# A squeeze-and-expand convolution block: one product per output row pair in three of four steps, the lower band's planes on GpSimd, a quarter of the statistics on ScalarE

## The edit

`FOUR` becomes (0, 1, 2): step 0 also makes its SUM product once and gets a `base` on VectorE. The first expand-1x1 tile of an image moves from the odd to the even banks and ahead of the first DIFF product. GpSimd makes the lower band's planes of the next image at the end of a period (`combine_lower`); VectorE makes those of the upper band alone. ScalarE sums channel chunk 0 and its squares (`statistic`: two passes per band, 128x1568 each, written over the `planes` buffer, the sums by accumulation), and VectorE turns the sums into mean and variance (`channel_sums`) instead of eight `bn_stats` and one aggregation. The matmul of the group means moves behind the UPPER product of step 2, that of the spread behind tile 6. The first image's period is arranged anew in VectorE: the next image's upper-band statistics come before its first planes. The orders in ScalarE, GpSimd, VectorE and the load queue follow.

```diff
-    FOUR = (1, 2)
+    FOUR = (0, 1, 2)
...
-    E1_IN_EVEN, E1_IN_ODD = (2, 4), (0,)
+    E1_IN_EVEN = (0, 2, 4)
... TensorE
             def period(m, k, has_next, has_second):
                 i, b = m * PER_LOOP + k, k % 2
+                tile1(i, 0)
                 diff_plane(i, 0)
-                tile1(i, 0)
-                upper_rows(i, 0)
-                lower_rows_sum(i, 0)
+                sum_plane(i, 0)
+                upper_plane(i, 0)
                 tile1(i, 1)
-                lower_rows(i, 0)
+                lower_plane(i, 0)
...
                 sum_plane(i, 2)
-                if has_next:
-                    group_means(i + 1)
                 tile1(i, 5)
                 upper_plane(i, 2)
                 if has_next:
+                    group_means(i + 1)
+                tile1(i, 6)
+                if has_next:
                     group_spread(i + 1)
-                tile1(i, 6)
                 lower_plane(i, 2)
... ScalarE
+            def statistic(i, b, g, n):
+                act.wait_ge(landed[b][g][0], (i - b) * 8 + 16)
+                if (g, n) == (0, 0):
+                    wait(act, channels_done, i * CHANNEL_STEPS)
+                wait(act, act_sums_done, ACT_SUMS * i + 2 * g + n)
+                nowhere = planes[:, :, :, :].rearrange("p (h n) r c -> p h (n r c)", h=HALVES)
+                act.activation(nowhere, x_block(b, g, 0), (ACT.Identity, ACT.Square)[n], bias=images[b][:, 0, 0, 0:1],
+                               scale=-1.0, accum_out=act_sums[:, g, n:n + 1]).then_inc(act_sums_done, 1)
...
                 store1(i, b, 0, 0)
+                if has_next:
+                    act.wait_ge(p_low_done, i * SUBS + SUBS)
+                    statistic(i + 1, 1 - b, 1, 0)
+                    statistic(i + 1, 1 - b, 1, 1)
                 relu1(i, 3)
...
+                if has_next:
+                    unload_squeeze(i + 1, 0)
+                if has_second:
+                    statistic(i + 2, b, 0, 0)
+                store1(i, b, 1, 1)
                 if has_next:
                     unload_squeeze(i + 1, 1)
-                store1(i, b, 1, 1)
+                if has_second:
+                    statistic(i + 2, b, 0, 1)
... GpSimd
+            def combine_lower(i, group):
+                pool.wait_ge(p_low_done, i * SUBS + group + 1)
+                if group == 0:
+                    own = band_pairs(1)
+                    pool.wait_ge(rows_done, i * QUARTERS + QUARTERS)
+                    pool.tensor_tensor(planes[:, SUM, :, :], own[:, :, 1, :], own[:, :, 0, :], ALU.add)
+                    pool.tensor_tensor(planes[:, DIFF, :, :], own[:, :, 1, :], own[:, :, 0, :],
+                                       ALU.subtract).then_inc(planes_done, 1)
+                else:
+                    pool.tensor_tensor(planes[:, UPPER:LOWER + 1, :, :].rearrange("p t r c -> p r t c"),
+                                       band_pairs(1, -1), band_pairs(1, 1), ALU.subtract).then_inc(planes_done, 1)
...
                 if has_next:
                     s_split_low(i + 1, 0)
+                    combine_lower(i + 1, 0)
+                    combine_lower(i + 1, 1)
                 finish3(m, k, 3, 0)
... VectorE
+            def channel_sums(i, b):
+                count = HALVES * HROWS * W
+                wait(dve, mean_done, i)
+                dve.wait_ge(act_sums_done, ACT_SUMS * (i + 1))
+                dve.tensor_reduce(act_sum, act_sums[:, :, :].rearrange("p g n -> p n g"), AXIS.X,
+                                  ALU.add).then_inc(act_sum_step, 1)
+                dve.wait_ge(act_sum_step, 2 * i + 1)
+                dve.tensor_scalar(act_part, act_sum[:, 0:1], 1.0 / count, act_sum[:, 0:1], ALU.mult,
+                                  ALU.mult).then_inc(act_sum_step, 1)
+                dve.tensor_scalar(mean_var[:, 0, 0:1], act_sum[:, 0:1], -1.0 / count, images[b][:, 0, 0, 0:1], ALU.mult,
+                                  ALU.add).then_inc(channels_done, 1)
+                dve.wait_ge(act_sum_step, 2 * i + 2)
+                dve.tensor_scalar(mean_var[:, 0, 1:2], act_sum[:, 1:2], act_part, 1.0 / count, ALU.subtract,
+                                  ALU.mult).then_inc(channels_done, 1)
...
+            def planes_free(i, later):
+                dve.wait_ge(act_sums_done, ACT_SUMS * (i + 1) + 2 * later)
... VectorE's period
-                combine(i, 1, 0)
-                combine(i, 1, 1)
-                if first:
-                    for g, c in ((0, 2), (0, 0), (0, 3), (0, 1), (1, 2)):
-                        statistics(1, 1, g, c)
+                if k == 0:
+                    statistics(1, 1, 1, 2)
+                if has_next:
+                    statistics(i + 1, 1 - b, 1, 1)
+                base(m, k, 0)
+                add_even(m, k, 0)
                 low(i, 1, 0)
-                add_even(m, k, 0)
+                add_odd(m, k, 0)
                 low(i, 1, 1)
-                if has_next:
-                    statistics(i + 1, 1 - b, 1, 0)
...
+                    statistics(i + 1, 1 - b, 1, 3)
+                    pieces_wait(i + 1, 0)
+                    channel_sums(i + 1, 1 - b)
+                    channel_statistics((3,))
+
+                base(m, k, 2)
+                if has_next:
                     norm_means(i + 1)
-
-                base(m, k, 2)
-                if has_next:
                     norm_variance(i + 1)
                     norm_weights(i + 1)
+                add_even(m, k, 2)
+                if has_next:
                     norm_bias(i + 1)
-                add_even(m, k, 2)
                 add_odd(m, k, 2)
...
-                    combine(i + 1, 0, 0)
-                    combine(i + 1, 0, 1)
+                    planes_free(i + 1, has_second)
+                    combine_upper(i + 1, 0)
+                    combine_upper(i + 1, 1)
... VectorE, before the first period
+            for c in (1, 2, 3):
+                statistics(1, 1, 0, c, c == 1)
+            planes_free(0, True)
+            combine_upper(0, 0)
+            combine_upper(0, 1)
```

More of the change, by code:

```diff
@@ L20 @@
 NORM_STEPS = 13
+ACT_SUMS = 4
 PLANES = 4
@@ L42, in fire_kernel @@
     E1S = QUARTERS * MC
+    CHANNEL_STEPS = KC + 1
     assert 2 * S == P and C == 2 * E and MC == 2 and KS == 3
@@ L98, in fire_kernel @@
         pieces = sb("pieces", [P, KC, HALVES * QUARTERS, STATS_WIDTH])
+        act_sums = sb("act_sums", [P, BANDS, 2])
         mean_var = sb("mean_var", [P, KC, 2])
@@ L112, in e1_banks @@
         def e1_banks(j):
-            return even_banks if j in E1_IN_EVEN else odd_banks if j in E1_IN_ODD else shared_banks
+            return even_banks if j in E1_IN_EVEN else shared_banks
         mean_ps = sq_banks[1][:, QC:QC + 2 * KC].rearrange("p (k t) -> p k t", t=2)
@@ L117, in fire_kernel @@
         shift_ps = sq_banks[1][:, QC + 3 * KC:QC + 3 * KC + 1]
+        act_sum = sq_banks[1][:, QC + 3 * KC + 1:QC + 3 * KC + 3]
+        act_part = sq_banks[1][:, QC + 3 * KC + 3:QC + 3 * KC + 4]
         norm_ps = sq_banks[1][:, QC + 3 * KC + 4:QC + 9 * KC + 4].rearrange("p (n k) -> p n k", k=KC)
@@ L138, in band_rows, with band_pairs @@
             return rows[:, g * BROWS + 1:(g + 1) * BROWS + 1, :].rearrange("p r c -> p (r c)")
+        def band_pairs(g, off=0):
+            begin = g * BROWS + 1 + off
+            return rows[:, begin:begin + BROWS, :].rearrange("p (r t) c -> p r t c", t=2)
         def x_block(b, g, k):
@@ L153, in fire_kernel @@
         channels_done = sem("channels_done")
+        act_sums_done = sem("act_sums_done")
+        act_sum_step = sem("act_sum_step")
         mean_done = sem("mean_done")
@@ L240, in period @@
                                 sp.wait_ge(e1_stored[b][g][c], (i - b) * 8 + 16)
+                                load(i + 2, b, g, c)
                             sp.wait_ge(e3_out, 2 * (i * SUBS + g * MC + c + 1))
                             load(i + 2, b, g, MC + c)
-                            if g == 0:
-                                load(i + 2, b, g, c)
             images_run(sp, period)
@@ L269, in group_means @@
             def group_means(i):
-                pe.wait_ge(channels_done, i * KC + KC)
+                pe.wait_ge(channels_done, i * CHANNEL_STEPS + CHANNEL_STEPS)
                 wait(pe, rows_done, i * QUARTERS)
@@ L308, in tile1 @@
                 if banks is even_banks:
-                    pe.wait_ge(even_added, i * SUBS + SUB_OF_E1[j])
-                elif banks is odd_banks:
-                    wait(pe, odd_added, i * SUBS + SUB_OF_E1[j])
+                    wait(pe, even_added, i * SUBS + SUB_OF_E1[j])
                 else:
@@ L337, in lower_rows_sum @@
                 wait(pe, odd_added, i * SUBS + s)
-                pe.wait_ge(e1_relu, i * E1S + 1)
                 plane(odd_banks, s // MC, SUM, s % MC, True, False)
@@ L476, in period @@
                 i, b = m * PER_LOOP + k, k % 2
+                relu1(i, 0)
                 if k > 0:
@@ L479, in period @@
```

(115 more changed lines are left out.)

2 lines of the change are left out of this document (removed).

## The program it belongs to

```python
def _L0_conv_ref(x, squeeze_w, squeeze_b, expand1x1_w, expand1x1_b, expand3x3_w, expand3x3_b):
    s = relu(einsum('oc,nchw->nohw', squeeze_w, x) + squeeze_b[None, :, None, None])
    e1 = relu(einsum('oc,nchw->nohw', expand1x1_w, s) + expand1x1_b[None, :, None, None])
    e3 = conv_general_dilated(s, expand3x3_w, window_strides=(1, 1), padding=((1, 1), (1, 1)))
    e3 = relu(e3 + expand3x3_b[None, :, None, None])
    return concatenate([e1, e3], axis=1)

def _gn(v, G=32, eps=1e-5):          # per group of 16 channels
    return (g - mean(g)) / sqrt(var(g) + eps)

x = x + _L0_conv_ref(_gn(x), ...)
```

## Where the time went without the edit

| | |
|---|---|
| time, median of 3 | 1540.14 us (1539.99 to 1544.46) |
| profiled execution: its own time / its span | 1542.65 us / 1540.8 us |
| TensorE matmul busy | 1490.6 us, 97% |
| TensorE weight load busy | 1247.9 us, 81% |
| VectorE busy | 1236.4 us, 80% |
| ScalarE busy | 816.9 us, 53% |
| GpSimd busy | 1134.4 us, 74% |
| granted TensorE clock, mean | 0.994 of full speed |
| chain that ended last, by engine | PE 91%, GpSimd 2%, VectorE 2%, DMA 2% |
| HBM traffic | 207.03 MB read, 205.52 MB written, 268 GB/s |

### One profiled run, no edit

One profiled execution on the slowest core, in us unless ns is written; L12 is line 12 of the kernel. 1 busy time (PEld: TensorE's weight loads), 2 busy tenths in 40 slices (PEclk: granted clock), 3 DMA queues, 4 the chain that ended last, 5 costly groups with the idle time before them and its releaser, 6 DMA issues.

```text
span 1540.8 us, 38179 instructions
## 1 busy us (share of the span) xinstructions
PE 1490.6 (97%) x14592; PEld 1247.9 (81%) x14592; DVE 1236.4 (80%) x2277; ACT 816.9 (53%) x1062; POOL 1134.4 (74%) x589
## 2 busy tenths in 40 slices
PE   2799999999999999999999999999999999999997
PEld 1688889888889888889888889888889887888886
DVE  7787887887888888887887888888888887878852
ACT  1455555555555555555555555555555554555554
POOL 3477787777787777787777887777887776877777
PEclk9899999999999999999999999999999999999999
DMA  9377877778877777877788877778877788777734
GB/s 311 125 280 286 309 271 258 268 278 293 305 266 267 265 281 293 302 266 265 267 283 294 295 257 275 269 288 294 290 263 268 269 293 294 276 251 262 277 141 178
DMA packets 140614, 415.07 MB, mean 269 GB/s; under 512 B 8592, under 2 KB 8976, under 8 KB 140432
## 3 DMA queue, kind: packets, MB, share of 16 engines
q1 hardware_dynamic: 70800, 207.05, 40.1%
q10 hardware_dynamic: 69632, 205.54, 34.8%
HBM read 207.03 MB, written 205.52 MB: 268 GB/s over the span
## 4 chain that ended last, share of the span: by engine, by line
PE 91%; POOL 2%; DVE 2%; DMA 2%; issue 1%; SPq 1%; ACT 1%; POOLq 0%; ACTq 0%; DVEq 0%
PE odd L298 26%; PE squeeze L264 21%; PE even L298 19%; PE shared L298 13%; PE shared L319 6%; PE even L319 2%; PE odd L319 1%; PE squeeze L282 1%; POOL stage L567 1%; DMA image<-expand_w_dram 1%; DVE pieces L618 1%; POOL image L559 1%; DMA image<-x_dram 1%; PE squeeze L272 1%; PE squeeze L276 1%
## 5 line engine op out<-in xcount | busy, mean ns | idle before, releaser
L567 POOL TENSOR_TENSOR stage<-stage,image 128x784 f32<-128x784 f32 x256 | 515.6, 2014 | 287.9 <-ACT stage L461 287.9
L618 DVE BATCH_NORM_STATS2 pieces<-image 128x6 f32<-128x392 f32 x1024 | 497.0, 552 | 26.6 <-DMA image<-x_dram 26.0
L559 POOL TENSOR_TENSOR image<-e_kept,image 128x784 f32<-128x784 f32 x256 | 501.6, 1974 | 7.2 <-ACT e_kept L453 7.2
L461 ACT ACTIVATE stage<-stage,e_bias 128x784 f32<-128x784 f32 x256 | 243.2, 951 | 218.2 <-DVE stage L713 142.0
L264 PE MATMUL squeeze<-image,wsq 128*64 128x392 f32 x2048 | 345.3, 495 | 1.2 <-ACT rows L426 1.2
L264 PEld LDWEIGHTS squeeze<-image,wsq 128*64 128x64 f32 x2048 | 144.8, 138 | 180.8 <-issue 178.9
L298 PE MATMUL odd<-p_high,w_high 64*128 64x398 f32 x1536 | 269.9, 346 | 0.0
L298 PE MATMUL odd<-p_low,w_high 64*128 64x398 f32 x1536 | 266.3, 341 | 0.0
L298 PE MATMUL odd<-p_high,w_low 64*128 64x398 f32 x1536 | 265.9, 341 | 0.0
L453 ACT ACTIVATE e_kept<-shared,e_bias 128x784 f32<-128x784 f32 x160 | 146.6, 916 | 193.6 <-PE shared L319 166.5
L683 DVE TENSOR_TENSOR p_low<-planes,p_high 128x784 fp32r<-128x784 f32 x128 | 155.1, 1212 | 59.7 <-ACT p_high L433 58.3
(11 more groups left out here) (76 smaller groups left out, 2118.5 us busy)
## 6 DMA issues: line engine op xcount, KB each, us to landing
image<-x_dram SPq DMA_DIRECT2D x256, 784.0 KB, 7.5
out_dram<-image ACTq DMA_DIRECT2D x128, 784.0 KB, 5.7
out_dram<-stage ACTq DMA_DIRECT2D x128, 784.0 KB, 4.8
image<-expand_w_dram SPq DMA_DIRECT2D x2, 576.0 KB, 11.6
wsq_raw<-squeeze_w_dram SPq DMA_DIRECT2D x1, 128.0 KB, 12.8
image<-expand_w_dram SPq DMA_DIRECT2D x2, 64.0 KB, 12.1
averager<-group_mean_dram SPq DMA_DIRECT2D x1, 64.0 KB, 9.8
sq_bias_raw<-squeeze_b_dram SPq DMA_DIRECT2D x2, 0.2 KB, 9.5
```

The source lines that it names most:

```text
L461: act.activation(rows_of, rows_of, ACT.Relu, bias=e_bias[:, chunk:chunk + 1]).then_inc(e3_relu, 1)
L559: pool.tensor_tensor(res, e1_kept[j % 2][:, :, :], res, ALU.add).then_inc(e1_out, 1)
L567: pool.tensor_tensor(rows_of, rows_of, x_rows, ALU.add).then_inc(e3_out, 1)
L618: dve.bn_stats(pieces[:, k, 2 * q + h, :], images[b][:, k, h, q * QC:(q + 1) * QC]).then_inc(pieces_done, 1)
```

## On the chip

The kernel now needs 1.6% more time.

The changed kernel takes 1567.27 us (median of 5, 1556.19 to 1571.26) against 1541.82 us before (1539.99 to 1544.46): ratio 1.0158, 95% interval 1.0121 to 1.0195. It is slower; 1490 us was forecast. The profiled execution, the fastest of the five, took 1556.19 us.

A forecast was written before the change was run, and what follows sets the result against it. The prediction took TensorE to bound the steady state, at 46.27 us per image. From 1540 us it took 52 for the product, added 6 for the later means and took 4 at the start: 1490 us, range 1481 to 1507.

The forecast's parts named there:

- One product less: On TensorE, one SUM plane product removed per image saves 1.63 us, 52 us over 32 images, all on the path.
- the later means: The chain from mean to scaled squeeze weights starts one UPPER product later: 0.2 us per image given back, 6 us.
- The start: Of 9.0 us of VectorE statistics on the chain, more than half moves ahead of the first planes: about 4 us saved.
- TensorE bounds the steady state: The chain of waits runs through TensorE's matmuls almost without a break; one image takes 46.27 us, squeeze to squeeze.
- GpSimd's planes fit into the 6.2 us for which it is idle: At the turn of a period, GpSimd's added planes, about 4 us per image, fit into its 6.2 us idle time.
- The rival of the prediction: Fuller GpSimd and ScalarE queues hold back a relu or bank by over 2.1 us per image: about 1555 us; slower 0.05.

## Looking back

### Why the prediction was wrong

The kernel got slower (1567 us for 1542) because the change made a loop that TensorE isn't part of longer than TensorE's work per image: store, load, statistics, planes, GpSimd, store again. It took 47.4 us in the round read (47.2 us per image on average); TensorE, left to itself, needs 45.0.

**One product less is 1.63 us per image: right, but not to be had.** With the stores of the 3x3 half cut to 4 of 14 rows and GpSimd's planes cut to one of seven row pairs, all matmuls and waits being kept, the kernel took 1489.95 us. Its period was 45.03 us for 46.45 before. The saving of 1.42 is the forecast's 1.63 less 0.2 for the later means, but the agreement is in part luck: most periods fell from 46.27 to 44.7 us, by nearly the whole product, and the mean lies higher because three periods took 47 to 48 us. That 0.2 us goes to the means isn't shown.

**The start, forecast at 4 us, gave 9.0 us.** The squeeze of image 1 begins at 73.9 us instead of 82.9 in the changed kernel. The term was too small; that doesn't bear on the loss.

**That TensorE bounds the steady state, and that GpSimd's planes fit into the 6.2 us for which it is idle: this is the step that failed.** The planes take 4.4 us, near the 4 of the forecast, but they don't fit. They overwrite a buffer and so wait for VectorE's low parts of the upper planes, and in the kernel before the first of these ended 3.4 us before GpSimd's hole did. In the kernel after, GpSimd stands idle for 5.0 us until that low part is done, makes the planes, and then runs without a gap for 37 us. Nor was the hole spare time of a free engine: the block that ended it had come through VectorE behind the same low parts. These wait for the upper planes, the planes for the statistics of the last load to land, that load for a store, and the store for GpSimd. So a loop round GpSimd and the transfers stood beside TensorE already. Before the change it had slack: the upper planes waited for squeezed rows, with the loads already there, 29 times in 32 images, by 0.98 us in the period read. After it they did so 3 times, and VectorE stood idle for 217.5 us waiting for loads, for 26.0 before. The forecast asked this loop for 1.4 us less per image and put 4.4 us of work into it.

**The transfers were put at nothing: they are in no term of the sum.** From the issue of the store that gates the last upper-band loads to their landing took 14.3 us before (725.38 to 739.69) and 19.8 us after (585.48 to 605.24). The bytes are the same; they run more together. The two loads in flight were issued 5.3 and 4.6 us before that store, and now 2.6 and 1.8 us before it, and the store took 9.1 us for 6.1. The last load took 9.7 us for 7.3. Of the loop, these 5.5 us are the part that grew; the stretch from the upper planes to that store even shrank, from 29.0 to 25.7 us. With the transfers at their old 14.3 us the same round would come to about 42 us, less than TensorE's 44.7 (an estimate from these figures). The Trainium skill, DMA: Bandwidth & Descriptors, section "Queues, rings and completion order", says that each DMA engine goes round among the queues that have work, packet by packet; the trace agrees, as far as a store beside two loads lands later here.

**The runs eased the loop at four places, and each gave time back.** All are edits of the changed kernel (1567.3 us). Issuing one load ahead of another load's wait for a store, with no work moved between engines: 1527.3 us. Taking the statistics of the last load behind the planes: 1543.2 us; there the wait for a load came back ahead of step 0's `base`. Storing 4 of the 14 rows of each 3x3 block: 1521.0 us, and DMA's share of the chain fell from 28% to 2%. Making one of the seven row pairs of GpSimd's planes: 1532.7 us. None alone reached 1490 us. With the thin stores a second loop is seen, of 45.5 us in most periods, from GpSimd's planes over the residual adds, ScalarE's relu and TensorE back to the planes. Thin stores and thin planes together opened both: 1489.95 us, with 93% of the chain on TensorE.

**The rival of the prediction** (fuller in-order queues of GpSimd and ScalarE hold back a relu or a bank by over 2.1 us per image, 1555 us) came nearer in time, but it named the loop that came second: with the thin stores its loop cost 0.8 us in most periods (45.5 for 44.7). It had GpSimd rightly and missed the transfers. ScalarE's statistics alone are not the cause: the kernel with thin stores and thin planes has them all and runs at TensorE's pace. Leaving them out and giving them back to VectorE made it 1579.9 us, with four more statistics ahead of the upper planes.

**What stays open.** With the lower planes back on VectorE the kernel took 1608.3 us, with a new cost in sight (planes of 2.3 and 2.6 us beside a busy GpSimd, 3.05 us of waiting on TensorE), so no run separates GpSimd's planes from the rest of the change at full work. The product saved without any of the moves wasn't tried; with 0.98 us of slack in the period read, the old loop might have held back part of it.

### What to carry to other kernels

An engine's idle time is a place for work only in the part that is left when what the new instruction waits for is done, and only if what ended it may come later. Ask what the new instruction waits for, and follow that back, through loads and stores too, to see whether it comes round to the same engine. In a pipeline that loads into the buffers it stores from, store and load are a leg of a loop, and its length must be compared with the period that is hoped for, not with the one that is. When the limiting engine loses work, the next loop stands close behind: here TensorE's period could fall from 46.3 to 44.7 us, and two loops stood above that, of 47.4 and of 45.5 us.

### What was not expected of the hardware

In the kernel with the lower planes back on VectorE, its subtraction of rows (128x784, both inputs in SBUF) took 0.97 us with GpSimd idle and 2.64 us with GpSimd at work, while its statistics (one input in SBUF) kept 1.97 us for four beside a busy GpSimd. In the kernels before and after, in the one period read of each, the DMA engines stand nearly idle for 7 to 8 us (34 and 58 GB/s) and run at 395 and 414 GB/s for the last 10 and 7 us, so a mean of 268 and 265 GB/s said nothing of how crowded the last transfers are.
